# Two attention blocks on one core: the setup moved inside the first, the first x of the second prepared in the MLP before it, and batch 1's qkv scheduled later

**Trace summary.** How to read it: one execution, slowest core, us unless ns; L and a number is a source line. 1 busy time by engine, 2 the same in 40 slices (tenths; PEclk the granted TensorE clock), 3 DMA queues, 4 the chain that set the end, 5 groups by cost and what they waited for, 6 DMA issues and landing times. The chain is left out here.

```text
span 1450.7 us, 18946 instructions
## 1 busy us (share of the span) xinstructions
PE 1286.0 (89%) x7033; PEld 894.8 (62%) x7033; DVE 791.7 (55%) x1643; ACT 609.0 (42%) x1142; POOL 371.3 (26%) x379
## 2 busy tenths in 40 slices
PE   6449999988978996669999989789999999999998
PEld 1345444534437885544445444378899999999997
DVE  2426677765714565136666657236655565555445
ACT  2222667654654442124666646535432222222221
POOL 1343436343552112333242434621100000000000
PEclk9675899988999998758999999989999999999999
DMA  7001111111302000011111113010101101100000
GB/s 222 18 23 52 51 50 50 54 46 44 113 1 66 1 1 17 0 53 52 57 50 54 51 46 120 1 66 13 34 5 46 34 5 33 30 21 1 17 17 33
DMA packets 36574, 59.71 MB, mean 41 GB/s; under 512 B 5791, under 2 KB 19604, under 8 KB 36482
## 3 DMA queue, kind: packets, MB, share of 16 engines
q1 hardware_dynamic: 36482, 58.50, 12.2%
HBM read 27.49 MB, written 2.41 MB: 21 GB/s over the span
## 5 line engine op out<-in xcount | busy, mean ns | idle before, releaser
L900 DVE TENSOR_REDUCE neg_max_a<-ps_m 128x1 f32<-128x512 f32 x512 | 329.6, 685 | 216.6 <-PE ps_m L578 216.1
L720 ACT ACTIVATE probs_a<-ps_e 128x512 f32<-128x512 f32 x512 | 272.4, 595 | 113.7 <-PE ps_e L566 112.7
L1403 ACT ACTIVATE G_m<-ps_h,b1T 128x512 f32<-128x512 f32 x180 | 123.8, 688 | 391.8 <-PE ps_h L1641 391.6
L1528 DVE CAST HHI_m<-G_m 128x512 fp32r<-128x512 f32 x180 | 76.4, 424 | 233.2 <-ACT G_m L1403 230.3
L578 PE MATMUL ps_m<-STK 54*128 54x512 f32 x512 | 164.4, 476 | 33.9 <-DMA STK<-src 19.2
L1655 PE MATMUL ps_y<-W,HHI_m 128*128 128x288 f32 x864 | 178.2, 300 | 0.0
L566 PE MATMUL ps_e<-STK 55*128 55x512 f32 x512 | 152.8, 501 | 14.7 <-ACT probs_a L720 14.5
L1655 PEld LDWEIGHTS ps_y<-W,HHI_m 128*128 128x128 f32 x864 | 146.3, 192 | 7.4
L646 PE MATMUL ps_x<-Wqkv,XS 128*128 128x432 f32 (+1 forms) x448 | 122.8, 428 | 28.4 <-POOL XS L1013 22.5
L1641 PE MATMUL ps_h<-XS_m,W 128*128 128x512 f32 (+1 forms) x567 | 142.4, 395 | 0.0
L1655 PE MATMUL ps_y<-W,HLO_m 128*128 128x288 f32 x432 | 129.2, 299 | 0.0
(11 more groups left out here) (173 smaller groups left out, 1630.3 us busy)
## 6 DMA issues: line engine op xcount, KB each, us to landing
STK<-src SPq DMA_DIRECT2D x384, 72.0 KB
raw_m<-in_L_cond_w SPq DMA_DIRECT2D x12, 576.0 KB, 4.1
W_raw<-in_L_cond_w SPq DMA_DIRECT2D x8, 576.0 KB, 5.5
X<-in_x SPq DMA_DIRECT2D x1, 2304.0 KB, 15.1
gates<-mod_rows SPq DMA_DIRECT2D x4, 576.0 KB, 3.8
out<-X SPq DMA_DIRECT2D x4, 576.0 KB, 3.0
wm<-in_L_cond_w_mod SPq DMA_DIRECT2D x1, 1728.0 KB
wm<-in_L_cond_w_adaln SPq DMA_DIRECT2D x1, 1728.0 KB
```

What stands on the lines that cost most here:

```text
L720: act.activation(probs[:, tile % 3, pr, jl, :], ps_e[:, e % E_RING, :], ACT.Exp, scale=SCALE).then_inc(exp_done, 1)
L900: dve.reduce_max(neg_max[:, group % 2, jl, pr, i:i + 1], ps_m[:, jl, :], AX, negate=True).then_inc(max_done, 1)
L1403: act.activation(G[:, c % 3, :], ps_h[:, c % 3, :], ACT.Gelu_apprx_tanh, bias=S["b1T"][l][:, NHC * e + c:NHC * e + c + 1]).then_inc(gelu_d ...
L1528: dve.tensor_copy(HHI[:, c % 3, :], G[:, c % 3, :]).then_inc(h_hi, 1)
```

**Old kernel.**

- time, median of 3: 1451.07 us
- time of the profiled execution: 1452.49 us
- span of its trace: 1450.7 us
- PE (TensorE matmul) busy: 1286.0 us, 89%
- DVE (VectorE) busy: 791.7 us, 55%
- ACT (ScalarE) busy: 609.0 us, 42%
- POOL (GpSimd) busy: 371.3 us, 26%

**Task.**

```python
# layer 1 (layer 2: no _ln of q and k, and a mixture of experts for the MLP)
mod = jax.nn.swish(c) @ w_mod + b_mod
sh_msa, sc_msa, g_msa, sh_mlp, sc_mlp, g_mlp = jnp.split(mod, 6, axis=1)
xn = _ln(x) * (1 + sc_msa[:, None, :]) + sh_msa[:, None, :]
qkv = xn @ w_qkv + b_qkv
qkv = qkv.reshape(B, N, 3, NH, HD).transpose(2, 0, 3, 1, 4)
q, k, v = (qkv[0], qkv[1], qkv[2])
q = _ln(q, g_q)
k = _ln(k, g_k)
attn = jax.nn.softmax(jnp.einsum('bhqd,bhkd->bhqk', q, k) * HD ** (-0.5), axis=-1)
o = jnp.einsum('bhqk,bhkd->bhqd', attn, v)
o = o.transpose(0, 2, 1, 3).reshape(B, N, H) @ w_proj + b_proj
x = x + g_msa[:, None, :] * o
xn2 = _ln(x) * (1 + sc_mlp[:, None, :]) + sh_mlp[:, None, :]
h = jax.nn.gelu(xn2 @ w1 + b1, approximate=True)
x = x + g_mlp[:, None, :] * (h @ w2 + b2)
```

**Patch.**

- Setup is no longer a block of its own: its work sits inside attention 1's steps. Loads are issued in the order of need (condition, x of batch 0, the first third of layer 1's w_mod, attention weights, then the rest). The modulation is computed directly as columns (the weight as the stationary operand, 4 columns moving); only the gates are still computed as rows. The columns of layer 1's second half are computed at step -33, all of layer 2's at step -22.
- Batch 0 of attention 1 is modulated and split by ScalarE and VectorE (first_stack, first_rest).
- Batch 0 of attention 2 is normalised, transposed, modulated and split during the last batch of MLP 1. The stacks' and values' ones are no longer written again for layer 2.
- Batch 1's qkv comes 12, 8, 4 and 0 steps later for its four tiles, and the split of its x 13 steps later.
- The first group's k side is loaded by ScalarE's queue, the q side by SyncE's.
- Statistics of batches 1 to 3 are taken from step -60 on.

```diff
--- before.py
+++ after.py
@@ setup() removed, class Setup in its place @@
-def setup(nc, sem, sb, pb, layers, S):
...
+    def load(self, sp):
+        S, layers, x = self.S, self.layers, self.layers[0]["x"].rearrange("b (t p) c -> p (b t) c", p=P)
+
+        def mod(l, cols, there):
+            L = layers[l]
+            sp.dma_start(self.wm[l][:, :, cols], L["w_mod"][0:2 * P, cols].rearrange("(k p) n -> p k n", p=P)
+                         ).then_inc(there, 16)
+            sp.dma_start(self.wm_rest[l][0:CR, cols], L["w_mod"][2 * P:C, cols]).then_inc(there, 16)
+            sp.dma_start(self.wm_rest[l][CR:CR + 1, cols], L["b_mod"].rearrange("(a n) -> a n", a=1)[:, cols]
+                         ).then_inc(there, 16)
+
+        sp.dma_start(self.cond[:, :], layers[0]["cond"]).then_inc(self.cond_in, 16)
+        sp.dma_start(S["X"][:, 0:TB, :], x[:, 0:TB, :]).then_inc(self.x_in[0], 16)
+        mod(0, slice(0, 2 * C), self.mod_in[0])
+        self.weights.load(sp)
+        for i, g in enumerate(("g_q", "g_k")):
+            for jl in range(2):
+                sp.dma_start(S["gain"][HALF_ROWS * jl:HALF_ROWS * jl + HALF_ROWS, i:i + 1],
+                             layers[0][g].unsqueeze(1).to_broadcast([HD, 2])).then_inc(self.gain_in, 16)
+        mod(0, slice(2 * C, 6 * C), self.mod_in[1])
+        sp.dma_start(S["X"][:, TB:T, :], x[:, TB:T, :]).then_inc(self.x_in[1], 16)
+        for l, L in enumerate(layers):
+            sp.dma_start(self.b1_rows[l][:, :], L["b1"].rearrange("e (k p) -> (e k) p", p=P)
+                         ).then_inc(self.b1_in, 16)
+        mod(1, slice(0, 6 * C), self.mod_in[2])
+
+    def store_rows(self, sp, l):
+
+        sp.wait_ge(self.rows_done, 2 * l + 2)
+        for n, part in enumerate((2, 5)):
+            sp.dma_start(self.S["mod_rows"][l][:, C * part:C * part + C], self.rows[:, l, n, :]
+                         ).then_inc(self.rows_out, 16)
+
...
+    def copy_rows(self, act, l, ps_e):
+
+        act.wait_ge(self.modt_ps, l + 2)
+        for n in range(2):
+            act.activation(self.rows[:, l, n, :], ps_e[0:B, 1 + n, 0:C], ACT.Copy).then_inc(self.rows_done, 1)
+
+    def transposed_cond(self, pe, ps):
+
+        ident = self.S["ident"]
+        pe.wait_ge(self.ident_step, 2)
+        pe.wait_ge(self.silu_done, 1)
+        for k, rows in ((0, P), (1, P), (2, CR)):
+            mm = pe.transpose(ps[0:rows, 500 + 4 * k:504 + 4 * k],
+                              self.cond_silu[:, P * k:P * k + rows], ident[0:B, 0:B])
+        mm.then_inc(self.ct_ps, 1)
+        pe.wait_ge(self.ct_done, 1)
+        pe.wait_ge(self.ct_ones, 1)
+
+    def columns(self, pe, l, ps, parts):
+
+
+        for v, part in parts:
+            for k in range(3):
+                at = 4 * (3 * v + k)
+                for r in range(3 if k == 2 else 1):
+                    rows = slice(CR * r, CR * r + CR) if k == 2 else slice(0, P)
+                    cols = slice(C * part + P * k, min(C * part + P * k + P, C * part + C))
+                    for kk in range(2):
+                        pe.matmul(ps[rows, at:at + 4], self.wm[l][:, kk, cols], self.condT[:, kk, :],
+                                  start=(kk == 0), stop=False)
+                    mm = pe.matmul(ps[rows, at:at + 4], self.wm_rest[l][:, cols],
+                                   self.condT[0:CR + 1, 2, :], start=False, stop=True)
+        return mm
+
+    def gate_rows(self, pe, l, ps_e):
+
+        for n, part in enumerate((2, 5)):
+            cols = slice(C * part, C * part + C)
+            for kk in range(2):
+                pe.matmul(ps_e[0:B, 1 + n, 0:C], self.condT[:, kk, :], self.wm[l][:, kk, cols],
+                          start=(kk == 0), stop=False)
+            pe.matmul(ps_e[0:B, 1 + n, 0:C], self.condT[0:CR + 1, 2, :], self.wm_rest[l][:, cols],
+                      start=False, stop=True)
+
+    def first_columns(self, pe, ps):
+
+        pe.wait_ge(self.mod_in[0], 48)
+        self.columns(pe, 0, ps, ((0, 0), (1, 1))).then_inc(self.modt_ps, 1)
+
+    def other_columns(self, pe, l, ps, ps_e):
+
+        pe.wait_ge(self.mod_in[l + 1], 48)
+        if l == 1:
+            pe.wait_ge(self.rows_done, 2)
+        self.gate_rows(pe, l, ps_e)
+        self.columns(pe, l, ps, ((2, 3), (3, 4)) if l == 0 else ((0, 0), (1, 1), (2, 3), (3, 4)))
+        pe.wait_ge(self.b1_in, 32)
+        n_rows = self.layers[l]["E"] * NHC
+        pe.transpose(ps[:, 64:64 + n_rows], self.b1_rows[l][:, :], self.S["ident"][0:n_rows, 0:n_rows]
+                     ).then_inc(self.modt_ps, 1)
+
...
@@ the schedule @@
+QKV_LATER = [12, 8, 4, 0]
+X_SPLIT_LATER = 13
+REST_STATS_AT = -60
+REST_ROOT_AT = -53
+LATE_MOD_AT = [-33, -22]
...
+def due_later(n, offset, later, which=due):
+
+
+    if due(n, offset) == 1:
+        return None if later else 1
+    return 1 if due(n - later, offset) == 1 else which(n, offset)
+
+
+def due_qkv(n, offset, i):
+
+
+    return due_later(n, offset, QKV_LATER[i])
...
@@ attention @@
+    first = 0 if start else 1
+    REST, NEXT = (1, 2) if start else (0, 1)
+    BANKS = SharedBanks(first)
...
                 if i == 0 and h == 0:
-                    pe.wait_ge(xs_done, SPLITS * (b + 1))
-                    if b == 0:
-                        pe.wait_ge(ones_ready, 2)
+                    if b >= 1:
+                        pe.wait_ge(xs_done, SPLITS * b)
+                    elif start:
+                        pe.wait_ge(first_lo, SPLITS)
+                        pe.wait_ge(xs_ones, 1)
+                        pe.wait_ge(start.w_ready, 1)
...
+            if start:
+                start.transposed_cond(pe, ps_e[:, 0, :])
+                start.first_columns(pe, ps_e[:, 0, :])
             for n in range(FIRST_STEP, LAST_STEP + 1):
                 now, ahead = step_of(n), step_of(n + MAX_LEAD)
+                if start and n in LATE_MOD_AT:
+                    later = LATE_MOD_AT.index(n)
+                    start.other_columns(pe, later, ps_m[:, 0, :] if later else ps_e[:, 0, :], ps_e)
...
+            def first_stack(c):
+
+
+                k, turn = BANKS.at("xt", c, 0)
+                act.wait_ge(full[k], turn)
+                act.wait_ge(start.modt_done, 1)
+                rows = 3 * CR if c == 2 else P
+                dst = xt_rest[:, :] if c == 2 else xt[:, c, :]
+                act.activation(dst, ps_x[0:rows, k, :], ACT.Identity, bias=modT[0:rows, 0, c, 0:1],
+                               scale=modT[0:rows, 1, c, 0:1]).then_inc(free[k], 1)
+                act.wait_ge(free[k], turn)
+                hi = XS[0:3 * CR, 4, :] if c == 2 else XS[:, c, :]
+                act.activation(hi, dst, ACT.Copy).then_inc(first_hi, 1)
+
+            def first_keys():
+
+                act.wait_ge(src_done, 2)
+                if start:
+                    act.wait_ge(rows_ready, 1)
+                for jl in range(2):
+                    for at in range(len(PARTS)):
+                        act.dma_start(f(STK[0][64 * jl + HD * at:64 * jl + HD * at + HD, 1, :, :]),
+                                      f(src[2 * HD * jl:2 * HD * jl + 2 * HD, PARTS[at][1], :])
+                                      ).then_inc(loaded[0], 16)
+
+            if start:
+                start.silu(act)
             act.preload_act_table_set("natural_log_exp_and_others")
-            root_of(0, slice(0, TB))
+            if start:
+                root_of(0, slice(0, TB))
...
+                if n == REST_ROOT_AT:
+                    root_of(REST, slice(TB, T))
                 if n == MLP_STATS_AT + 1:
-                    root_of(2, slice(0, TB))
+                    root_of(NEXT, slice(0, TB))
+                if n == QK_AT[0][1] + 3:
+                    first_keys()
+                if start:
+                    for c in range(3):
+                        if n == XT_AT[c] + 1:
+                            first_stack(c)
+                    if n == XT_AT[2] + 2:
+                        act.wait_ge(start.weights.centred, 3)
+                        for piece in range(QKV_PIECES):
+                            start.weights.hi_one(act, piece)
...
+            if start:
+                start.take_cond(dve, ps_e[:, 0, :])
+                dve.wait_ge(start.x_in[0], 16)
+                statistics(0, range(TB))
+                coefficients(0, slice(0, TB))
+                start.take_columns(dve, 0, 0, ps_e[:, 0, :], (0, 1))
+                start.weights.centre(dve)
             dve.memset(ps_o[:, :], 0.0).then_inc(o_ready, 1)
-            statistics(1, range(TB, T))
-            coefficients(1, slice(TB, T))
...
+                if start:
+                    if n == XT_AT[2] + 2:
+                        for c in range(3):
+                            first_rest(c)
+                        for piece in range(QKV_PIECES):
+                            last = start.weights.lo_one(dve, S["picks"], piece)
+                        last.then_inc(start.w_ready, 1)
+                    if n == LATE_MOD_AT[0] + 3:
```

(188 more changed lines are left out.)

314 lines of the change are left out of this document (85 added, 229 removed).

**Forecast.** It took chains of engines waiting for one another at both attentions' beginnings as the bound: 46 us (attention 1) plus 32 (attention 2) minus 14 given back, net 64 us faster, so 1388 us, 80% between 1373 and 1403.

**Effect.** Change in run time: -3.0%.

The kernel after takes 1407.05 us, the median of 4 runs (1406.76 to 1413.86), against 1451.70 us for the kernel before in the same comparison (4 runs, 1449.93 to 1455.49). The ratio is 0.9702, with a 95% interval of 0.9675 to 0.9729: 44.6 us faster, where the prediction said 64, and 4 us beyond the slow end of its range.

A forecast was written before the change was run, and what follows sets the result against it.

The forecast's parts named there:

- 46 us off the time of the first score: Attention 1's beginning: qkv about 37 us earlier, 5 up to the heads' transposes, 4 from the load; sum 46 us.
- The start of qkv: Attention 1: last attention weight at 13 us, centring and splitting some 9, so qkv near 23, about 37 us earlier.
- From the first qkv matmul to the heads' transposes: Attention 1: 35 us shrink by 5, since batch 1's split no longer sits before the head norm on GpSimd.
- From those transposes to the first score: Attention 1: the first load, ending a wait of 9.83 us, is spread over two queues and gives 4 us.
- batch 1's qkv, moved among the first scores: Both attentions: one moved tile fits the load's wait, the other costs about 6 us at the low clock; 12 together.
- The load on two queues: Both attentions' beginnings: the first load's 12 issues of about 1 us, spread over two queues, give 4 us each.
- The stack ready at the barrier: Attention 2's beginning: with the stack ready at the barrier, qkv starts 17 us earlier.
- 32 forecast: Attention 2's beginning: 17 us from qkv's start, about 11 from batch 1's two early tiles, 4 from the load; sum 32.
- MLP 1 gave back: MLP 1: the x prepared there costs TensorE, which is full there, about 2 us.

**Why the prediction was wrong: the late modulation products had no term in its sum.**

The main cause of the measured gain is that both attentions begin their qkv with shorter chains of waits in front of it: attention 1's first qkv matmul came 32.4 us earlier (27.25 instead of 59.60 us), and attention 2's at its barrier instead of 17.65 us behind its first statistics. The second part is shown by a run: with that x prepared in attention 2 again, the kernel took 16.9 us more. The first part is read from the traces; no run has the setup back as a block of its own. Batch 1's later qkv gave 13.0 us, by the run without it.

The main cause of the shortfall is modulation work on TensorE, placed behind attention 1's first qkv, in front of the first score. The gain was 44.6 us instead of the forecast 64, so 19 were missing. With the late column products alone left out (layer 1's second half and all of layer 2's), the kernel took 1390.04 us instead of 1407.05: 17.0 us less.

**The step that failed.** The prediction followed attention 1 from qkv through the head norm and the load to the first score, and took 46 us off the time of the first score. Traced, it was 19.8 us (110.21 before, 90.42 after). The sum has no term at all for the modulation that the diff moves behind qkv. It counted as nothing, without a reason given. Point by point:

- The start of qkv was put at 23 us; it came at 27.25. Layer 1's first modulation columns held TensorE from 7.4 to 16.25, so x's transposes began at 16.25, and VectorE, which takes the columns before it centres the weights, began centring at 16.65. Some 4 us short.
- From the first qkv matmul to the heads' transposes, 30 us were forecast, 35.0 had been before, and 38.4 were measured. At 52.7 the head norm's variance was ready, but the root of it stood in ScalarE's queue behind the copy of the gate rows, which waited for TensorE's products until 60.69 us. The root ran at 61.28. With that copy and the other engines' late work moved behind the head norm, the transposes started at 60.10 instead of 65.67, but the first score was only 2.8 us earlier and the time the same (1407.43): the products of layer 2 still stood in front of it, and they ran at a lower granted clock (0.57 instead of 0.67).
- From those transposes to the first score, 11 to 12 us were forecast, 15.6 had been before, and 24.8 were measured. From 67.5 to 86.8 TensorE did layer 2's modulation without a gap. The load's twelve issues, meanwhile, were over by 77 us. With layer 2's columns alone left out the first score was at 81.20 and the time 1399.06 us.

The missing term is not all of it. The forecast put the first score at 64 us (110.2 - 46); without the late columns it came at 74.35. Of these 10 us, 4.5 lie before qkv (27.46), 2 up to the transposes (31.9 us), in front of which the gate rows still stood, and some 3 up to the first score (14.95 us), where TensorE waited 4.35 us for GpSimd's split of batch 1 and not for the load.

**Why the products are so dear.** With four columns moving, the time of a product is that of loading its weight: in the first columns (7.40 to 16.25 us) the weight loads filled 8.49 of 8.85 us. There loads of 128 columns took 321 ns with 128 rows and 310 with 33; loads of 32 columns took 148 and 138. So the product of the last 33 rows (32 channels and the bias) costs as much as a full one, and each product of the program is issued twice (60 in the trace for the 30 of the program). The last 32 channels are moreover computed three times, once for each row group that needs them. The Trainium skill, on the page "TensorE: Matmul & The Clock Gate", section "LDWEIGHTS (loading the stationary operand)", says that this time goes with the columns and not with the rows. The trace agrees on the rows. The page's formula, the columns divided by 1.2 in ns, gives an estimate of 107 ns for 128 columns and 27 for 32, a third and less than a fifth of what these float32 loads took; here the measured times decide.

All modulation now holds TensorE for 8.85 + 11.0 + 19.35 = 39.2 us. As rows, before, it held it for 15.5 us (10.7 to 26.2, layer 1) and 9.5 (28.5 to 38.0, layer 2), 25.0 together, with transposes and waits for ScalarE besides. Both sums mix a slower and a faster pace. At a granted clock of 1.00 in the same trace, one part of 288 columns took 2.81 us as columns and 1.64 as rows (two gates in 3.28 us). The new form saves hops between engines and costs TensorE some 14 us more. That is free only where TensorE is idle, and behind qkv it no longer was.

**What was given back, and wasn't.** The prediction took 6 us off in each attention for batch 1's qkv, moved among the first scores, because TensorE was nearly full there (18.74 of 20 us). That was wrong. Attention 1 was 19.8 us ahead at its first score and 18.4 at MLP 1's first matmul: 1.4 given back. Attention 2 went from 43.7 ahead at its first score to 46.3 at its last: nothing given back. From attention 2's first score to its first exponential's matmul it took 31.2 us before and 30.6 after, though more of batch 1's qkv lies in it (49 matmuls instead of 28). The granted clock of these stretches was 0.58 before and 0.89 after. The price had been taken at the low clock (0.55, 640 to 660 us), and that level did not stay when the order of the work changed: with batch 1's qkv back at its old steps the like stretch had 0.68. Why the level differs is not shown; TensorE had idled for over 9 us shortly before the first score in both kernels (9.35 us right ahead of it before, 9.11 us ending 3.7 us ahead of it after). That variant took 1420.01 us, 13.0 more; 10.0 arose in attention 2, while in attention 1 its first score was 3.1 us later and MLP 1's beginning only 0.5.

**The load on two queues** was to give 4 us in each attention. In attention 2 it gave nothing. With all twelve transfers on one queue the first score was 33.90 us behind the first qkv matmul, with two queues 33.91, and the kernel took 1408.34 us, within the spread of the change. The second queue did end the transfers earlier, some 30.8 us behind the first qkv matmul instead of 33.4. But in both kernels TensorE waited 9.1 us for GpSimd's split of batch 1 and then had 3.6 us of other work in front of the first score. Even the slower load was in time for it, but for 0.33 us in which the score's weight load waited. The old wait's 9.4 us were no measure of what a faster load would give, since the same change moved another wait into its place.

**Attention 2 and MLP 1.** The stack ready at the barrier gave 17.6 us on the start of qkv, as forecast (17). On the first score attention 2 won 28.6 us (32 forecast); the load's 4 account for what is missing. MLP 1 gave back 3.3 us instead of 2: 1.8 in the stretch that holds the added transposes, and 1.5 in its first 8 us, where the granted clock was 0.79 instead of 1.00. Those 1.5 us are no price of the preparation: with x prepared in attention 2 the same beginning of MLP 1 was slow too (8.89 us at 0.71, where it had been 6.57 before and was 8.11 after). With that x prepared in attention 2 itself, the kernel took 1423.90 us, 16.9 more, of which the chain explains 10.4; the rest stays open.

**The balance.** In the traces the gain is 19.8 at attention 1's first score, minus 4.7 up to attention 2, plus 28.6 at attention 2's first score, plus 2.4 behind it: 46.1 us. Forecast were 46 - 6 - 2 + 32 - 6 = 64. Two errors partly offset each other: 26 us too many in attention 1's beginning, and 12 us taken off for moved qkv, of which 1.4 (by the traces before and after) to 2.6 (by the run with the old steps) were lost. That these two were of opposite sign was luck. That the kernel without the late columns came near the forecast (62 us below the 1451.70 of before, against 64) is owed to this as well, and is no sign that the rest of the sum was right.

**What to carry to other kernels.**

List every block of work that a change moves, price it on each engine from its number of instructions, and write down the wait it is to hide in; a block with no line in the sum costs nothing only by accident. When one operand of a product is a few columns wide, making them the moving side turns each product into little more than a weight load and multiplies the instructions: here 30 for a part of 288 columns where rows took 6, and 2.81 us where rows took 1.64. In engines that work in order, the consumer of late work belongs behind everything urgent, and a wait that is shortened must be checked against the one that would end next.

**What the runs showed of the hardware.**

- The same 149 instructions of TensorE, back to back from the late products of layer 2 to the first score, took 22.90 us at a granted clock of 0.67 after the change, 25.65 at 0.57 with the other engines' late work moved, and 25.60 at 0.57 with the load on one queue; their order there was the same. Some 2 us before them TensorE had been idle for 5.0 us in the first and third, and not at all in the second, so the idle time right before doesn't explain the level. The difference of 2.7 us is as large as the effects that two of the experiments looked for.
- At the very beginning the profile prints a granted clock of 1.00 while the durations say otherwise. Before the change, four matmuls of 128x432 took 3.04 us at 10.68, 15.17 and 19.67 us, and 1.61 from 23.72 on, with the same 1.00 for all of them. There durations are the better guide. After the change the 1.00 beside the first columns (7.40 to 16.25 us) is no better: a part of 288 columns took 4.4 us there and 2.81 later (71.57 to 74.38).
